# Layer 0's softmax sums: three chains folded into one by VectorE before TensorE sums it

## What was changed

Two new operations on VectorE (F) add the second and then the third chain of a head onto its first. S now sums the ninth step's tile and that one chain, in three column groups; the second set of matmuls (T on TensorE) is gone, and ScalarE copies 96 rows of sums. The ninth step's product, the sums and the copy of the accumulator stand one step later in the plan, and that product goes into the fourth column group.

```diff
@@ -108,7 +108,7 @@
     plan = list(prologue)
     steps = [(h, p) for h in range(heads) for p in range(pairs)]
     queue, later = [], {}
-    for i in range(len(steps) + pv_lag + 11):
+    for i in range(len(steps) + pv_lag + 12):
         if i < len(steps):
             h, p = steps[i]
             if p == 0 and h + 2 < heads:
...
@@ -123,12 +123,14 @@
             h, p = steps[i - pv_lag]
             if p % 2:
                 plan += [("W", h, p - 1), ("W", h, p)]
+            if p == CHAINS[2][0]:
+                plan.append(("F", h, 0))
             elif p == pairs - 1:
-                plan.append(("W", h, p))
+                plan.append(("F", h, 1))
+        if 0 <= i - pv_lag - 1 < len(steps):
+            h, p = steps[i - pv_lag - 1]
             if p == pairs - 1:
-                if sums:
-                    plan += [("S", h), ("T", h)]
-                plan.append(("E", h))
+                plan += [("W", h, p), ("S", h), ("T", h), ("E", h)]
                 if h % per_group == per_group - 1:
                     g = h // per_group
                     later.setdefault(i + 2 + sums, []).append(("Y", g))
...
@@ -504,7 +506,11 @@
                 pool.wait_ge(s_exp, n)
                 if p == CHAINS[chain_of(p)][1]:
                     if c >= NCH:
-                        pool.wait_ge(s_m, m_uses[("T", (c - NCH) // len(CHAINS))])
+                        was, k = divmod(c - NCH, len(CHAINS))
+                        if k:
+                            pool.wait_ge(s_fold, 2 * was + k)
+                        else:
+                            pool.wait_ge(s_m, m_uses[("S", was)])
                     elif c % NCH >= 2:
                         pool.wait_ge(s_v, T0)
                     pool.tensor_tensor(into, pt[:, (n - 1) % NPT0, :], pt[:, n % NPT0, :], ALU.add).then_inc(s_padd, 1)
...
@@ -547,8 +553,8 @@
             elif item[0] == "T":
                 h = item[1]
                 psM = psR[:, ring[("S", h)] % NR, :]
-                act.wait_ge(s_m, m_uses[item])
-                act.activation(totals(h), psM.rearrange("p (k n) -> p k n", k=KO), ACT.Copy).then_inc(s_tot, 1)
+                act.wait_ge(s_m, m_uses[("S", h)])
+                act.activation(totals(h)[0:96], psM[0:96].rearrange("p (k n) -> p k n", k=KO), ACT.Copy).then_inc(s_tot, 1)
             elif item[0] == "Y":
                 psM = psR[:, ring[item] % NR, :]
                 act.wait_ge(s_m, m_uses[item])
...
@@ -622,6 +628,13 @@
                 dve.wait_ge(s_mg, h + 1)
                 with nc.allow_low_precision(reason="an exact difference of two numbers, rounded once"):
                     dve.tensor_reduce(mz[:, h % 2, :, 97], nmax[:, h % 2, :, :], AX.X, ALU.add).then_inc(s_ml, 1)
+            elif item[0] == "F":
+                _, h, i = item
+                own_chain, other = (chains[(len(CHAINS) * h + k) % NCH] for k in (0, 1 + i))
+                dve.wait_ge(s_padd, adds_through(h, CHAINS[1 + i][-1]))
+                if i:
+                    dve.wait_ge(s_fold, 2 * h + 1)
+                dve.tensor_tensor(own_chain, own_chain, other, ALU.add).then_inc(s_fold, 1)
             elif item[0] == "E":
                 h = item[1]
                 dve.wait_ge(s_pv, PAIRS0 * (h + 1))
...
@@ -713,35 +726,27 @@
                     else:
                         pe.wait_ge(s_ones, 1)
                 for kt in range(2 * p, min(2 * p + 2, T0)):
-                    r, q = rows(kt, N0), kt % 4
+                    r, q = rows(kt, N0), 3 if kt == T0 - 1 else kt % 4
                     mm = pe.matmul(psO[32 * q:32 * q + 32, :], V[0:r, kt, h * D0:(h + 1) * D0],
                                    pt[0:r, n % NPT0, (kt % 2) * 512:(kt % 2) * 512 + 512],
-                                   start=(kt < 4), stop=(kt >= T0 - 4), skip_group_check=True)
+                                   start=(kt < 4), stop=(T0 - 5 <= kt != T0 - 2), skip_group_check=True)
                 mm.then_inc(s_pv, 1)
             elif k == "S":
                 h = item[1]
                 r, slot = rows(T0 - 1, N0), bb[("B", h, PAIRS0 - 1)] % NPT0
                 c = chains[len(CHAINS) * h % NCH]
-                pe.wait_ge(s_padd, adds_through(h, CHAINS[0][-1]))
-                pe.matmul(psM[32:64, :], ones[0:r, :], pt[0:r, slot, 0:512], start=True, stop=False, skip_group_check=True)
+                pe.matmul(psM[0:32, :], ones[0:r, :], pt[0:r, slot, 0:512], start=True, stop=True, skip_group_check=True)\
+                  .then_inc(s_first, 1)
+                pe.wait_ge(s_fold, 2 * (h + 1))
                 for e in range(2):
-                    mm = pe.matmul(psM[64 + 32 * e:96 + 32 * e, :], ones[:, :], c[:, 512 * e:512 * e + 512],
-                                   start=True, stop=False, skip_group_check=True)
-                mm.then_inc(s_first, 1)
-            elif k == "T":
-                h = item[1]
-                psM = psR[:, ring[("S", h)] % NR, :]
-                pe.wait_ge(s_padd, ADDS * (h + 1))
-                for q in range(4):
-                    c = chains[(len(CHAINS) * h + 1 + q // 2) % NCH]
-                    mm = pe.matmul(psM[32 * q:32 * q + 32, :], ones[:, :], c[:, 512 * (q % 2):512 * (q % 2) + 512],
-                                   start=(q == 0), stop=True, skip_group_check=True)
+                    mm = pe.matmul(psM[32 + 32 * e:64 + 32 * e, :], ones[:, :], c[:, 512 * e:512 * e + 512],
+                                   start=True, stop=True, skip_group_check=True)
                 mm.then_inc(s_m, 1)
             elif k == "Y":
                 pe.wait_ge(s_tot, 4 * (item[1] + 1))
                 for j in range(4):
-                    mm = pe.matmul(psM[32 * j:32 * j + 32, :], sel[:, 3, :],
-                                   totals(4 * item[1] + j), start=True, stop=True, skip_group_check=True)
+                    mm = pe.matmul(psM[32 * j:32 * j + 32, :], sel[0:96, 3, :],
+                                   totals(4 * item[1] + j)[0:96], start=True, stop=True, skip_group_check=True)
                 mm.then_inc(s_m, 1)
             elif k == "X":
                 g = item[1]
```

More of the change, by code:

```diff
@@ L420, in layer0_attention @@
     s_rows, s_zero = sem("l0_max_rows"), sem("l0_zeros")
-    s_padd, s_sum = sem("l0_chained"), sem("l0_sums")
+    s_padd, s_fold, s_sum = sem("l0_chained"), sem("l0_folded"), sem("l0_sums")
     s_first, s_tot, s_mg = sem("l0_first_sums"), sem("l0_sums_copied"), sem("l0_max_plus_hi")
@@ L426, in layer0_attention @@
     in_ring = [x for x in plan if x in ring]
-    m_uses = order(plan, "Q", "K", "M", "T", "Y", "X")
+    m_uses = order(plan, "Q", "K", "M", "S", "Y", "X")
     kq = order(plan, "Q", "K")
@@ L474, in _ @@
         sp.dma_start(wv1[:, :, :], ios["wv1"]).then_inc(s_wkv_mid, 16)
-        sp.wait_ge(s_m, m_uses[("T", H0 - 1)])
+        sp.wait_ge(s_m, m_uses[("S", H0 - 1)])
         sp.dma_start(wv[:, :, :], ios["wo0"]).then_inc(s_wo_mid, 16)
@@ L1520, in layout @@
     sel = np.zeros((P, 4, 32), np.float32)
-    sel[0::32, 3, :] = 1
+    sel[0:96:32, 3, :] = 1
     for p in range(P):
```

## The computation

```python
h = jnp.concatenate([x, latents], axis=1)
...
attn = jnp.einsum('bkhd,bnhd->bhkn', q, kmat) / DH
attn = jnp.where(full_mask[:, None, None, :], attn, -jnp.inf)
attn = jax.nn.softmax(attn.astype(jnp.float32), axis=-1).astype(q.dtype)
attn_out = jnp.einsum('bhkn,bnhd->bkhd', attn, v).reshape(b, k_len, H)
```

## The kernel as it stood

| what | value |
|---|---|
| time, median of 3 runs | 3970.37 us (3969.42 to 3970.38) |
| span of the profiled execution | 3972.2 us |
| TensorE (PE), VectorE (DVE), ScalarE (ACT), GpSimd (POOL) busy in the whole span | 95%, 65%, 57%, 50% |
| the same from 160 to 200 us, inside layer 0's attention of the first batch | 39.76, 25.15, 23.07, 27.28 us of 40 |
| granted TensorE clock from 160 to 200 us | 1.00 of full speed |

### Its profile

The page is one execution under the profiler, slowest core; times in us unless marked ns, Lnnn a source line. Parts: engine busy times, 40 slices in busy tenths (PEclk is TensorE's granted clock), DMA queues, the critical chain, the costliest instruction groups (busy, mean ns, idle before and its releaser), DMA issues. The chain is left out here.

```text
span 3972.2 us, 56880 instructions
## 1 busy us (share of the span) xinstructions
PE 3779.3 (95%) x19008; PEld 1981.1 (50%) x19008; DVE 2575.9 (65%) x6982; ACT 2262.2 (57%) x2685; POOL 1988.3 (50%) x1014
## 2 busy tenths in 40 slices
PE   7999899999899989999989999999998998999998
PEld 5444564443644466444464436644446443754443
DVE  4556448885656655888655655588855665558884
ACT  2556228887255612888625551388862555248885
POOL 2667125655366712655436670365543666036554
PEclk9999989999999998999999999899999999989999
DMA  4222331110322143111132223311112222321111
GB/s 125 44 45 48 137 91 28 23 22 34 97 44 55 39 144 87 27 22 22 55 76 46 54 53 138 83 23 23 20 65 66 55 55 69 123 75 22 22 20 65
DMA packets 96874, 232.59 MB, mean 59 GB/s; under 512 B 22628, under 2 KB 33636, under 8 KB 87720
## 3 DMA queue, kind: packets, MB, share of 16 engines
q1 hardware_dynamic: 94248, 225.25, 23.0%
q10 hardware_dynamic: 2304, 3.41, 0.3%
HBM read 123.02 MB, written 4.19 MB: 32 GB/s over the span
## 5 line engine op out<-in xcount | busy, mean ns | idle before, releaser
L1265 DVE CUSTOM_DVE_ANT_0 tile_b<-l_psR,hT 128x400 f32<-128x400 f32 (+1 forms) x2048 | 1070.7, 571 | 286.4 <-PE l_psR L1339 280.8
L1198 POOL TENSOR_TENSOR l_pt<-l_pt,l_maskT 128x1024 f32<-128x1024 f32 (+1 forms) x384 | 912.4, 2388 | 610.2 <-ACT l_pt L1223 610.2
L604 DVE TENSOR_REDUCE l_acc<-l_psR 128x1 f32<-128x424 f32 (+1 forms) x1280 | 703.8, 589 | 386.6 <-PE l_psR L681 378.7
L571 ACT ACTIVATE l_pt<-l_psB 128x1024 f32<-128x1024 f32 (+1 forms) x576 | 553.7, 976 | 249.7 <-PE l_psB L703 181.6
L1339 PE MATMUL l_psR<-split_w,qst 64*128 64x400 f32 (+1 forms) x2048 | 556.2, 449 | 26.6 <-PEq L1481 11.9
L1237 ACT ACTIVATE l_pt<-l_pt 128x1024 f32<-128x1024 f32 (+1 forms) x512 | 533.6, 1056 | 50.1 <-POOL l_pt L1198 48.3
L1339 PEld LDWEIGHTS l_psR<-split_w,qst 64*128 64x128 f32 x2048 | 265.1, 192 | 502.3 <-DVE l_acc L1265 366.8
L1382 PE MATMUL l_psO<-l_pt,V 128*32 128x512 f32 (+1 forms) x3328 | 477.4, 608 | 8.0 <-ACT l_pt L1237 7.0
L681 PE MATMUL l_psR<-l_kst,l_qst 128*128 128x424 f32 (+1 forms) x1280 | 449.0, 395 | 14.0 <-DVE l_acc L604 9.8
L1365 PE MATMUL l_psB<-qst,split_w 64*128 64x512 f32 (+1 forms) x1664 | 409.0, 421 | 5.9 <-ACT l_pt L1231 2.7
L1231 ACT ACTIVATE l_pt<-l_psB 128x1024 f32<-128x1024 f32 x320 | 327.6, 1024 | 133.8 <-PE l_psB L1369 126.1
(11 more groups left out here) (162 smaller groups left out, 4701.2 us busy)
## 6 DMA issues: line engine op xcount, KB each, us to landing
l_kst<-proj SPq DMA_DIRECT2D x192, 264.1 KB, 3.9
mid_w<-in_w SPq DMA_DIRECT2D x128, 256.0 KB, 3.7
split_w<-proj SPq DMA_DIRECT2D x192, 100.1 KB, 3.9
l_qst<-proj SPq DMA_DIRECT2D x256, 64.0 KB, 2.0
hT<-in_maskN SPq DMA_DIRECT2D x16, 800.5 KB, 11.0
qst<-proj SPq DMA_DIRECT2D x384, 32.0 KB
hT<-in_ctxT SPq DMA_DIRECT2D x15, 800.0 KB, 7.7
tile_c<-in_wo SPq DMA_DIRECT2D x8, 1024.0 KB, 6.3
```

Of the source, the lines that this page charges most:

```text
L571: act.activation(pt[0:r, n % NPT0, 0:w], psB[0:r, 2 * (n % 2):2 * (n % 2) + 2, :].rearrange("p a n -> p (a n)")[:, 0:w], ACT.Exp).then_inc ...
L604: dve.tensor_reduce(acc[:, h % 2, qt, c:c + 1], psR[:, ring[item] % NR, 0:w], AX.X, ALU.max).then_inc(s_red, 1)
L1198: pool.tensor_tensor(probabilities(n, r), probabilities(n, r), mask_of(t, r), ALU.add).then_inc(s_padd, 1)
L1265: dve.tensor_tensor_reduce(junk[:, n % 2, 0:hi - lo], bank(at)[:, 0:hi - lo], maskN[:, qt, lo:hi], 1.0, -3e38, ALU.add, ALU.max, acc[:, p ...
```

## Forecast, written ahead of the run

TensorE was taken to bound layer 0's attention, with VectorE's order deciding at head boundaries. Plus 29 us at boundaries, minus 7 at last heads, plus 3 at batch ends gave plus 25: 3995 us, range 3964 to 4028.

## Measured

New time over old: 1.0492, so slower.

The kernel takes 4165.61 us (median of 4 runs, 4162.42 to 4173.37) against 3970.38 before, beside it: 195 us more, a ratio of 1.0492 with a 95% interval of 1.0479 to 1.0505. The prediction was 3995, range 3964 to 4028.

What follows compares the result with a forecast made beforehand.

Steps and rivals of the forecast that it cites:

- What bounds the stage: Layer 0's attention: TensorE sets the pace, 39.8 of 40 us busy; VectorE beside it in program order, three PSUM buffers between.
- What the change removes: Second set of sums on TensorE, two rounds of four matmuls per head: about 0.87 us, 56 us for 64 heads.
- What an addition costs: Each of two new 128x1024 VectorE additions per head: 1.15 us back to back, from a row of 1.215 us.
- The span at a head's boundary: Last reduce to next head's first product: 7.2 us against 6.64, a loss of 0.55 at 52 boundaries, 29 us.
- The last two heads of a batch, and its end: No reduces of maxima there: one boundary before each gains 0.87, minus 7 us; batch's end loses 0.8 each, 3 us.
- The way to the other side: VectorE's additions fit its idle time, nearly all 56 us gained, about 3918 us; chance of over 0.2% faster 0.18.

## Looking back

### Why the prediction was wrong

The main cause of the 195 us is a collision between VectorE and GpSimd. VectorE's addition of two chains, both in SBUF, stands still while GpSimd's addition of two tiles in SBUF is in flight, and 27 of the 32 additions of the first batch fell into one. In a head in the middle of the batch they lasted 2.64 and 1.64 us, each 1.07 or 1.08 plus its overlap with GpSimd's; alone one lasts 1.21. With GpSimd's additions cut to 32 of 1024 columns at the two places of a head where they met VectorE's, and VectorE's whole, the kernel took 4006.0 us and not 4165.6; with a one-operand reduce of the same length in place of each addition, beside GpSimd's full additions, it took 4021.0. So 145 to 160 us of the loss are the collision with all that it sets off; the run with short GpSimd additions also takes work from GpSimd, the other does not. What is left, 34 to 49 us above the kernel before, is the plain time of two instructions of 1.2 us in VectorE's order.

The Trainium skill has the rule on the page "SBUF — State Buffer": a VectorE instruction with two SBUF inputs contends with a GpSimd instruction that reads SBUF (section "Who interferes with whom"), and the one that starts first keeps the shared ports for the whole instruction while the other is blocked (section "SBUF: two separate sides"). The trace agrees: with VectorE's additions cut to 64 of 1024 columns one still took 1.64 us, to 0.08 us after the end of GpSimd's addition, and one-operand reduces stayed at 1.21 us in the midst of one.

Step by step:

- **What bounds the stage.** TensorE, 39.8 of 40 us busy, with VectorE in strict order and a ring of three buffers between them. Right in the middle of a batch: there the longer additions came out as standstills of TensorE for a reduce, such as one of 1.43 us ahead of the matmuls of the maxima.
- **What the change removes.** Two rounds of matmuls, 0.87 us a head, 56 us. Right in kind: with a one-column memset in place of each addition a head (from one copy of its rows of maxima on ScalarE to the next) shrank from 15.47 to 14.69 us, by 0.78, but the kernel only to 3944.7, 27 us faster than before.
- **What an addition costs.** This step failed, and it is the main one. An addition was taken at 1.15 us from a row of the same shape, 1.215 us. That row reads one operand from PSUM, and in layer 1 it runs beside GpSimd's additions without harm: one lasts 1.22 us wholly inside a GpSimd addition of 2.40. The change's additions read both from SBUF. Shape and engine matched; the place of the second operand, and who else reads SBUF at that moment, did not. The two together came to 4.28 us and not 2.3.
- **The span at a head's boundary.** Forecast at 7.2 us, from the last reduce of a head to the first product of the next. With the change as made it measured 9.38, and 1.98 of the 2.2 us above the forecast are the longer additions. With GpSimd's additions cut short it measured 7.5 (164.17 to 171.69); a head was then 0.88 us longer than before (16.35 and 15.47), where the forecast loss was 0.55. So the sum was near but for that term. Its last link was not as said: the product was to wait for the copy of the accumulator, yet in the changed kernel the copy ended at 156.98 and the product began at 157.66. TensorE had been held up earlier, for 1.43 us ahead of matmuls of the maxima and for 0.47 when the sums waited for a ring buffer whose reduce stood behind the second addition.
- **The last two heads of a batch, and its end.** Two boundaries were to gain 0.87 us each, having no reduces of maxima behind the additions, and the batch's end was to lose 0.8. This failed too. In every batch the last two copies of rows of maxima stood 17.8 us apart and not 13.0, and from the last one to the middle part's first VectorE instruction it took 35.3 us and not 29.1: 11 us lost where 0.9 were to be gained. TensorE waited there for the additions themselves, 3.30, 1.89 and 4.16 us ahead of the sums of the last three heads of the first batch, as additions that met GpSimd's lasted up to 3.38 us. With GpSimd's additions cut short the two stretches of the first batch took 13.0 and 28.7 us, so here too it was the collision.
- **What the sum left out.** The granted clock. Before, layer 0 ran at 1.00. After, heads that kept it took 18.20 us; one in which it fell to 0.50 for some 6 us took 20.69. In that head TensorE had stood still for 1.44 us some 2 us before the fall. From 120 to 320 us the clock is 0.95 in the changed kernel and 1.00 in the run with GpSimd's additions cut short, so here the fall follows from the collision. How much of the 145 to 160 us it makes was not measured alone; an estimate is some 40 us. In the first batch four stretches between copies of rows of maxima with a clock of 0.83 to 0.88 are 4.2 to 4.4 us longer than with GpSimd's additions cut short, and one that kept the full clock is 1.85 longer. That is some 2.4 us more, at 16 places in four batches.
- **The way to the other side.** VectorE's idle time was to absorb the additions. That failed already without the collision: with one-operand reduces in place of the additions the kernel took 4021.0 us, with one-column memsets 3944.7, so the plain time cost 76 us where the shorter sums gave 27. Part of it is that the sums no longer run beside the ninth step's product. With memsets the two started together (both at 167.57 in one head); with one-operand reduces the product began at 168.43 and the sums at 169.51, when a reduce had freed their ring buffer.

### What to carry to other kernels

Price a VectorE instruction by a row with the same places of operands, not only the same shape: here an instruction with one operand in SBUF (a reduce, or an addition with its other operand in PSUM) took 1.2 us beside GpSimd, and an addition of two from SBUF 1.08 us plus whatever was left of GpSimd's instruction. Before work is moved to VectorE, look in the timeline for what GpSimd has in flight at the very place where it will stand; an instruction of GpSimd's of 2.4 us can then hold VectorE, and through an in-order queue and a short ring also TensorE. A wide spread between the shortest and the longest of one line in the trace can be a sign of it: in the kernel before, 16 additions with both operands in SBUF in the middle part (L899) had a median of 0.68 us and a maximum of 1.52, and the first four (428.36 to 431.69) had an operation of GpSimd's beside them (428.58, 1.36 us). That a collision made the longest of them is not shown.

### What the runs showed of the hardware

- The wait works both ways. Where VectorE's addition began first, GpSimd's was lengthened, to 3.29 us from 2.4 (timeline of the changed kernel):

```profile
135.45 1.22 DVE L637 TENSOR_TENSOR l_chains<-l_chains,tile_c 128x1024 f32<-128x1024 f32 x1
135.61 3.29 POOL L516 TENSOR_TENSOR tile_c<-l_pt 128x1024 f32<-128x1024 f32 x1 [1.15 <-ACT l_pt L577]
```

- The time held back is that of GpSimd's instruction, not VectorE's: an addition of 64 columns and one of 1024 both overlapped GpSimd's by 1.56 us at the same place, and ended 0.08 and 1.08 us after it. Both are 0.13 us less than such an addition took alone (0.21 and 1.21), so that all but that much of it was still to be done.
- TensorE's clock went to 0.50 in a head in whose first part TensorE was idle for 1.7 of 11.4 us (160.65 to 172.00), though the head before it, with 2.1 of 18.2 us idle, had kept 1.00 throughout.
